# Four layer norms that centre on TensorE and read the deviations from the bank, and one RMS norm taken from the variance of the norm before it

## The chip, the core and the metric

The program runs on one core of a Trainium2 chip. Its five instruction streams are TensorE (PE; its weight loads are PEld), VectorE (DVE), ScalarE (ACT), GpSimd (POOL) and SyncE (SP). They run on their own and meet at semaphores. The metric is the time of one execution on the device in microseconds; less is better.

## The reference, cut to what matters

The input x is 2 sequences of 1024 tokens with 128 features, 2048 tokens in all. Two layers follow, each an attention-like block and a mixture of experts, and behind each block stands a residual and a layer norm:

```python
def _layernorm(x, axis=-1, eps=1e-05):
    m = jnp.mean(x, axis=axis, keepdims=True)
    v = jnp.var(x, axis=axis, keepdims=True)
    return (x - m) / jnp.sqrt(v + eps)

x = _layernorm(x + _L0_attn_ref(x, ...))      # state-space block
x = _layernorm(x + _L0_ffn_ref(x, ...))       # 64 routed experts, 8 chosen, and 2 shared ones
x = _layernorm(x + _L1_attn_ref(x, ...))      # two attentions
x = _layernorm(x + _L1_ffn_ref(x, ...))       # 8 experts, one chosen
```

Inside `_L1_attn_ref` each of the two attentions has an RMS norm of its own input ahead of it:

```python
def rmsnorm(x, w):
    return x * jax.lax.rsqrt(jnp.mean(x * x, axis=-1, keepdims=True) + EPS) * w     # EPS = 1e-06
x = x + global_latent_attn(rmsnorm(x, norm1_w), ...)
x = x + local_gqa_attn(rmsnorm(x, norm2_w), ...)
```

The first of these two RMS norms reads just what the second layer norm gave.

## The kernel before

The activations lie turned: 128 features on the partitions, 2048 tokens along the free axis, in four chunks of 512 (`X`, cut by `tok(c)`). All instructions stand in the order in which the code writes them, one stream for each engine, and each stream works strictly in that order. Nothing is moved by a scheduler; what sets the time is which semaphore each instruction waits for.

PSUM has eight banks of 128x512 f32, `bank[0]` to `bank[7]`. A norm over features is a sum over partitions, so PE does it, by a product with a 128x128 matrix whose entries are all 1/128 (`K_MEAN`). Five norms are made by three functions, `pe_norm`, `act_norm` and `dve_norm`, with an index k. k = 0 is the layer norm behind the state-space block, k = 1 that behind the first mixture, k = 2 the RMS norm ahead of the first attention, k = 3 the RMS norm ahead of the second one, and k = 4 the layer norm behind the attentions. (The last layer norm is made on rows, in the last mixture, and is not touched.)

A layer norm of four chunks goes so, each step for c = 0 to 3:

- PE (L281): the mean of chunk c into bank c; it waits for the residual of the chunk (made by DVE: L723 ahead of k = 0, L980 ahead of k = 1, L1454 ahead of k = 3 and 4).
- DVE (L319): the deviations, X minus bank c, into `dev` in SBUF.
- ACT (L300): the square of the deviations.
- PE (L285): the mean of the squares, the variance, into bank 4 + c. PE's stream has all four means ahead of the first variance.
- ACT (L304, L306): a table's guess of the reciprocal root, and its square. ACT's stream has all four squares ahead of the first guess.
- DVE (L310, L311): one Newton step on the guess. L310 reads the variance from its bank and one operand in SBUF, L311 reads two in SBUF.
- DVE (L328): the product of `dev` and the root, into X.

An RMS norm has neither mean nor deviations, squares X itself, and ends with L325, which multiplies X, the root and the weight into `xn`. Between dependent instructions of DVE stands a wait for the one before (`link`).

What follows each norm:

- Behind k = 0 comes the first mixture. PE has, in this order: the first three products of its shared experts (`dense_in(0)` to `dense_in(2)`, L798, all of chunk 0, into banks 0, 1, 2), the router's logits of all 16 token tiles (`logit`, L790, 8 tiles into bank 5 and 8 into bank 6), and then `dense_in(3)`, `dense_out(0)` (L809), `dense_in(4)`, `dense_out(1)` and so on, 16 of each. The products need `normed`, a count of the chunks that DVE has finished. ACT makes the silu between them (L913). POOL splits each finished chunk of X into two halves of lower precision (L233, L234).
- Behind k = 1 comes k = 2 at once, and behind it the first attention's projections: PE makes a latent of each chunk (L1185, 32 rows of output), ACT copies it (L1238), and when all four are there, PE makes the keys (L1198), the queries of chunk after chunk (L1201), and head norms (L1209); DVE turns them (L1283 to L1285). POOL copies each chunk of X (L1053).
- Behind k = 4 come the router of the last mixture (L1526) and the turning of X into rows.

A 128x512 product of f32 shows in the trace as two matmuls of 128x512, one for each half of its weights; a 128x128 tile of logits also as two.

The lines that the waits of the first mixture hang on:

```python
def dense_in(n):
    c, kb = dense1[n]
    pe.wait_ge(normed, c + 1)
    ...
    pe.matmul(bank[n % 3][:, :], w1_plain[:, kb], X[:, tok(c)], start=True, stop=True).then_inc(dense_up, 1)
def logit(h):
    for t in range(8 * h, 8 * h + 8):
        pe.wait_ge(normed, max(2, t // 4 + 1))
```

## Time and profile before

| | us |
|---|---|
| median of 3 runs | 769.77 |
| lowest and highest of them | 767.78, 772.67 |
| the profiled execution, its own time | 770.84 |
| the profiled execution, its span | 769.0 |

Busy in that span: PE 614.7 us (80%), DVE 492.9 (64%), ACT 407.6 (53%), PE's weight loads 336.6 (44%), POOL 119.8 (16%). Of the chain that ended last, 51% lies on PE, 25% on DVE, 7% is issue, 7% ACT, 4% DMA. The mean granted clock of TensorE is 0.894 of its full 2.4 GHz: it stands at one of two levels, 2.4 or 1.2 GHz, which the views show as 1.00 and 0.50, and the same matmul takes twice as long at the lower one.

The norms lie at 135 to 152 us (k = 0), 291 to 306 (k = 1), 302 to 316 (k = 2), 506 to 522 (k = 3) and 626 to 643 (k = 4). To read what a norm costs, follow the chain of waits through its stretch, and then look in the timeline at what each engine did beside it. The time outside the span, 770.84 less 769.0, holds the start and the end of the execution.

### The profile page before, as it was taken

Reading aid. Unit: us, or ns where it says so; the run is one execution under the profiler, and the core shown is the slowest. Engines: PE = TensorE matmul, PEld = TensorE weight load, DVE = VectorE, ACT = ScalarE, POOL = GpSimd, SP = SyncE. Lnnn points to the kernel's source line nnn. Section 1 sums busy time; section 2 is a strip of 40 time slices with the busy share of each in tenths; the row PEclk is TensorE's granted clock in tenths of the full one; section 3 lists DMA queues with packets and bytes.
Section 4 is the critical chain, followed back from the end, with each engine's and each line's share of the span. In section 5 each row is a group of like instructions: output and inputs, shape, how many; then the busy total and the mean of one; then the engine's idle time right before and its main releaser. Section 6 shows DMA issues by size and latency. Waiting matters only on the chain.

```text
span 769.0 us, 11971 instructions
## 1 busy us (share of the span) xinstructions
PE 614.7 (80%) x4592; PEld 336.6 (44%) x4592; DVE 492.9 (64%) x959; ACT 407.6 (53%) x562; POOL 119.8 (16%) x131
## 2 busy tenths in 40 slices
PE   3978996799999997767999899948599965068890
PEld 1437774445888873231222222213233325057770
DVE  8999999874887786685341752456714657006765
ACT  4720111554777777357999999942466524013330
POOL 0100000840000004020000000011200000733654
PEclk9997998989999998786999999977699976579995
DMA  5008003000000006036300000000462100262521
GB/s 192 0 3 163 12 4 121 5 0 1 1 0 1 1 2 268 0 113 209 118 1 1 29 29 1 20 8 14 156 204 92 36 21 5 71 226 67 176 96 34
DMA packets 33406, 48.06 MB, mean 62 GB/s; under 512 B 13885, under 2 KB 20029, under 8 KB 32541
## 3 DMA queue, kind: packets, MB, share of 16 engines
q1 hardware_dynamic: 29332, 36.19, 14.8%
q0 software_dynamic: 3632, 10.90, 4.1%
q8 instruction: 37, 0.61, 0.4%
q10 hardware_dynamic: 384, 0.20, 0.1%
q14 instruction: 21, 0.16, 0.1%
HBM read 34.74 MB, written 10.34 MB: 59 GB/s over the span
## 4 chain that ended last, share of the span: by engine, by line
PE 51%; DVE 25%; issue 7%; ACT 7%; DMA 4%; POOL 3%; SPq 2%; ACTq 0%; POOLq 0%; DVEq 0%
PE banks L1391 7%; PE banks L1372 6%; ACT work L1423 4%; PE banks L1558 4%; PE banks L239 4%; PE banks L240 4%; PE banks L241 4%; DVE work L311 3%; PE banks L1568 3%; PE banks L1368 2%; DVE work L310 2%; PE banks L809 2%; POOL x_sorted L1647 2%; PE banks L840 2%; PE banks L798 2%
## 5 line engine op out<-in xcount | busy, mean ns | idle before, releaser
L1423 ACT ACTIVATE work<-banks 128x1024 f32<-128x1024 f32 (+2 forms) x192 | 173.5, 952 | 36.1 <-PE banks L1372 34.8
L1372 PE MATMUL banks<-half 32*128 32x512 f32 (+2 forms) x384 | 89.5, 490 | 14.6 <-POOL half L1069 6.7
L1391 PE MATMUL banks<-work,arena 128*32 128x512 f32 (+2 forms) x768 | 97.2, 579 | 2.6 <-DVE work L1463 2.1
L1372 PEld LDWEIGHTS banks<-half 32*128 32x128 f32 x384 | 35.6, 186 | 110.9 <-ACT work L1423 83.5
L1463 DVE TENSOR_TENSOR work<-work,cst 128x1024 f32<-128x1024 f32 x32 | 38.2, 1223 | 55.5 <-ACT work L1423 55.5
L926 ACT ACTIVATE arena<-banks,w_m_b 128x512 f32<-128x512 f32 x64 | 44.1, 690 | 29.6 <-PE banks L241 29.6
L989 DVE TENSOR_TENSOR arena<-arena,banks 128x512 f32<-128x512 f32 x64 | 43.9, 688 | 18.9 <-ACT arena L926 18.5
L1434 DVE COPY arena<-banks 128x512 f32<-128x512 f32 (+2 forms) x40 | 23.4, 584 | 48.8 <-PE banks L1391 48.8
L239 PE MATMUL banks<-half 128*128 128x512 f32 x128 | 52.2, 408 | 1.2 <-DVE half L902 1.2
L240 PE MATMUL banks<-half 128*128 128x512 f32 x128 | 49.9, 390 | 0.0
L241 PE MATMUL banks<-half 128*128 128x512 f32 x128 | 49.9, 389 | 0.0
L1706 DVE SCALAR_TENSOR_TENSOR arena<-banks,arena 128x128 f32<-128x128 f32 x30 | 9.1, 347 | 54.5 <-PE banks L1578 39.6
L902 DVE TENSOR_TENSOR half<-arena,half 128x512 fp32r<-128x512 f32 x64 | 43.8, 685 | 0.2
L1607 ACT ACTIVATE arena<-banks 128x256 f32<-128x256 f32 x15 | 5.8, 384 | 69.8 <-PE banks L1546 69.8
L935 ACT ACTIVATE half<-arena 128x512 fp32r<-128x512 f32 x64 | 39.9, 623 | 2.1 <-DVE arena L989 2.1
L407 PE MATMUL banks<-xn,arena 128*128 128x512 f32 x64 | 30.7, 643 | 12.7 <-DVE arena L607 12.7
L1445 DVE RECIPROCAL arena<-arena 128x128 f32<-128x128 f32 (+2 forms) x32 | 30.3, 946 | 13.4 <-DMA arena<-arena 13.4
L1558 PE MATMUL banks<-arena 128*128 128x256 f32 x120 | 31.1, 406 | 6.2 <-ACT arena L1607 6.2
L548 ACT ACTIVATE work<-banks 128x512 f32<-128x512 f32 x8 | 4.8, 597 | 58.0 <-PE banks L458 58.0
L1656 POOL DMA_INDIRECT out<-arena x30 | 29.2, 974 | 35.0 <-DVE arena L1738 28.3
L454 PE MATMUL banks<-work,arena 32*32 32x64 f32 x512 | 23.7, 284 | 11.8 <-DVE arena L711 8.2
L1636 POOL DMA_INDIRECT arena<-in_experts,arena x15 | 14.7, 982 | 109.6 <-DVE arena L1688 97.6
(273 smaller groups left out, 1191.7 us busy)
## 6 DMA issues: line engine op xcount, KB each, us to landing
half<-q_parts SPq DMA_DIRECT2D x32, 256.0 KB, 3.9
q_parts<-half SPq DMA_DIRECT2D x16, 256.0 KB, 3.9
arena<-in_rope SPq DMA_DIRECT2D x2, 1536.0 KB, 8.4
arena<-arena SPq DMA_DIRECT2D x48, 64.0 KB, 2.1
half<-k_parts SPq DMA_DIRECT2D x16, 128.0 KB, 2.9
x_sorted<-in_empty SPq DMA_DIRECT2D x1, 1950.0 KB, 14.3
arena<-x_sorted SPq DMA_DIRECT2D x15, 130.0 KB, 3.9
w_m_w<-in_m_w SPq DMA_DIRECT2D x1, 1280.0 KB, 5.5
```

The lines of the kernel that those rows point to most:

```text
L239: pe.matmul(o, wh, xh, start=start, stop=False)
L240: pe.matmul(o, wh, xl, start=False, stop=False)
L241: return pe.matmul(o, wl, xh, start=False, stop=stop)
L902: eng.tensor_tensor(low, hidw[n % 3], high.bitcast(f32), SUB).then_inc(split_done, 1)
L926: act.activation(hid[(n + 1) % 3], bank[(n + 1) % 3][:, :], ACT.Silu, bias=m1_b1[:, kb:kb + 1])\
L935: act.activation(h_halves[m % 3][0], hidw[m % 3], ACT.Copy).then_inc(high_done, 1)
L989: dve.tensor_tensor(hidw[n % 3], hid[(n + 1) % 3], bank[spread_bank[n % 3]][:, :], MUL)\
L1372: ins = pe.matmul(bank[kv][:, 0:4 * w].rearrange("p (h q) -> p h q", h=4), k_rows[n][r, b, k0:k0 + 128], q_rows[r, b, :, q0:q0 + w], start ...
L1391: ins = pe.matmul(bank[4 + o % 2][32 * kv:32 * kv + 32, 0:4 * w], vt[n][:, tile, kv, :], p[:, kv % 2 * CH:kv % 2 * CH + 4 * w], start=(kt ...
L1423: act.activation(p, two[hp][:, :, 0:4 * w], ACT.Exp, scale=HD ** -0.5).then_inc(exp_done, 1)
L1463: dve.tensor_tensor(v, v, causal, MUL).then_inc(masked, 1)
L1558: ins = pe.matmul(bank[2 + 2 * (j % 2) + k // 2][:, SL * (k % 2):SL * (k % 2) + SL], w_slice[j % NW][:, 128 * k:128 * k + 128], xt[j % 2], ...
```

## The change

The matrix that takes the mean gets a companion, `K_CENTER`, the identity less 1/128, in the constants (128 columns more). A product with it gives the deviations themselves, so PE leaves them in bank c. DVE's subtraction goes. ACT squares the deviations from the bank, and DVE's last product (L328, now L329) reads them there. `dev` in SBUF is no more; its place holds `z0`, a second guess.

The RMS norm k = 2 goes as a stage. The layer norm's result is dev / sqrt(v + e), and the mean of its square is v / (v + e), so the RMS norm's result is dev / sqrt(v (1 + r) + e r), with e and r the two epsilons, times the weight. At k = 1 ACT makes a second guess from the same variance (scale `ONE_RMS`, bias `EPS_BOTH`) and its square, in `xn`, and DVE makes a second Newton step and a second product from the bank's deviations (now L334) straight into `xn`. PE's latents wait for `xn_ready`, a count of these.

Banks 0 to 3 are now read until each chunk is finished. So `dense_in(1)` and `dense_in(2)`, which write banks 1 and 2, wait for two and three finished chunks, where they waited for one, and `dense_out(0)`, which writes bank 3, for all four.

The core of the diff:

```diff
-K_MEAN, K_HEAD, K_ID, K_CAUS, K_BAND, K_MAGIC, K_N = 72, 200, 328, 456, 584, 712, 745
+K_MEAN, K_HEAD, K_ID, K_CAUS, K_BAND, K_MAGIC, K_CENTER, K_N = 72, 200, 328, 456, 584, 712, 745, 873
...
+    c[:, K_CENTER:K_CENTER + 128] = np.eye(128) - 1.0 / 128
...
-                    pe.matmul(bank[c][:, :], const(K_MEAN, 128), X[:, tok(c)], start=True, stop=True)\
+                    pe.matmul(bank[c][:, :], const(K_CENTER, 128), X[:, tok(c)], start=True, stop=True)\
                         .then_inc(mean_ready, 1)
...
-                    act.wait_ge(dev_ready, ln_index[k] * NCH + c + 1)
-                act.activation(sq[:, tok(c)], X[:, tok(c)] if rms else dev[:, tok(c)], ACT.Square)\
+                    act.wait_ge(mean_ready, ln_index[k] * NCH + c + 1)
+                act.activation(sq[:, tok(c)], X[:, tok(c)] if rms else bank[c][:, :], ACT.Square)\
...
+                act.activation(y0[:, tok(c)], bank[4 + c][:, :], ACT.Abs_reciprocal_sqrt, bias=eps[:, rms:rms + 1])\
+                    .then_inc(guess_in, 1)
+                if k == 1:
+                    act.activation(z0[:, tok(c)], bank[4 + c][:, :], ACT.Abs_reciprocal_sqrt,
+                                   bias=eps[:, 3:4], scale=ONE_RMS).then_inc(guess_in, 1)
+                act.wait_ge(guess_in, NCH * norm_index[k] + c + 1 + (NCH if k > 1 else c + 1 if k == 1 else 0))
                 act.activation(sq[:, tok(c)], y0[:, tok(c)], ACT.Square).then_inc(guess_ready, 1)
+                if k == 1:
+                    act.activation(xn_tok(c), z0[:, tok(c)], ACT.Square).then_inc(both_ready, 1)
...
-            if not rms:
-                for c in range(NCH):
-                    dve.wait_ge(mean_ready, ln_index[k] * NCH + c + 1)
-                    dve.tensor_tensor(dev[:, tok(c)], X[:, tok(c)], bank[c][:, :], SUB).then_inc(dev_ready, 1)
...
-                    dve.scalar_tensor_tensor(X[:, tok(c)], dev[:, tok(c)], -0.5, y, MUL, MUL).then_inc(normed, 1)
+                    dve.scalar_tensor_tensor(X[:, tok(c)], dev, -0.5, y, MUL, MUL).then_inc(normed, 1)
+                if k == 1:
+                    z = z0[:, tok(c)]
+                    dve.wait_ge(both_ready, c + 1)
+                    rsqrt_step(dve, z, xn_tok(c), bank[4 + c][:, :], EPS_BOTH / ONE_RMS, 3.0 / ONE_RMS)
+                    dve.scalar_tensor_tensor(xn_tok(c), dev, norm_w[:, 0:1], z, MUL, MUL).then_inc(xn_ready, 1)
...
             def dense_in(n):
                 c, kb = dense1[n]
-                pe.wait_ge(normed, c + 1)
+                pe.wait_ge(normed, max(c, min(n, 2)) + 1)
...
                 if n == 0:
                     pe.wait_ge(late_in, 16)
-                if kb == KB1 and c == 2:
                     pe.wait_ge(normed, NCH)
...
-                pe.wait_ge(normed, NCH * (2 + n) + c + 1)
+                pe.wait_ge(normed if n else xn_ready, NCH * 2 * n + c + 1)
...
             for n in range(2):
-                pe_norm(pe, 2 + n, True)
+                if n:
+                    pe_norm(pe, 3, True)
```

Two places of the order show what moved; the line numbers are those of each kernel's own code. DVE, end of k = 1 and start of k = 2 in the kernel before (the last chunk of the one, then the weight's factor and the first chunk of the other):

```order
L310 SCALAR_TENSOR_TENSOR work<-banks,work 128x512
L311 SCALAR_TENSOR_TENSOR work<-work 128x512
L328 SCALAR_TENSOR_TENSOR X<-work 128x512
L315 TENSOR_SCALAR half_norm_w<-w_norm_w 128x2
L310 SCALAR_TENSOR_TENSOR work<-banks,work 128x512
L311 SCALAR_TENSOR_TENSOR work<-work 128x512
L325 SCALAR_TENSOR_TENSOR xn<-X,half_norm_w,work 128x512
```

DVE after the change, the whole first chunk of k = 1, with the residual ahead of it (L986):

```order
L986 TENSOR_TENSOR X<-X,banks 128x512
L320 TENSOR_SCALAR half_norm_w<-w_norm_w 128x1
L321 TENSOR_SCALAR half_norm_w<-w_norm_w 128x1
L315 SCALAR_TENSOR_TENSOR work<-banks,work 128x512
L316 SCALAR_TENSOR_TENSOR work<-work 128x512
L329 SCALAR_TENSOR_TENSOR X<-banks,work 128x512
L315 SCALAR_TENSOR_TENSOR xn<-banks,xn 128x512
L316 SCALAR_TENSOR_TENSOR work<-xn,work 128x512
L334 SCALAR_TENSOR_TENSOR xn<-banks,half_norm_w,work 128x512
```

The four subtractions ahead of the steps are gone, and the three instructions that k = 2 had for a chunk stand behind the three of k = 1 for the same chunk.

PE at the same place, before (L854 ends the mixture; L281 means, L285 variances, L1185 latents):

```order
L854 MATMUL banks<-half,w_m_b 128x512
L281 MATMUL banks<-X,cst 128x512 x4
L285 MATMUL banks<-work,cst 128x512 x8
L1185 MATMUL banks<-xn,w_g_down 32x512 x4
L1198 MATMUL banks<-arena,w_g_kv 32x512 x8
```

and after the change (L860, L283, L287, L1191 and L1204 are the same lines):

```order
L860 MATMUL banks<-half,w_m_b 128x512
L283 MATMUL banks<-X,cst 128x512 x4
L287 MATMUL banks<-work,cst 128x512 x4
L1191 MATMUL banks<-xn,w_g_down 32x512 x4
L1204 MATMUL banks<-arena,w_g_kv 32x512 x8
```

Four of the eight products with `K_MEAN` are gone, those of k = 2. Nothing else of PE's order moved.

## Rows read from the trace of the kernel before

**Rows 1.** Chain of waits, 138 to 159 us: start us, us, engine, tile, line, count.
```profile
138.86 0.70 DVE work L319
...
151.02 0.99 DVE X L328
...
152.05 1.97 PE banks L790 x8
...
158.98 0.86 PE banks L809 x2
```
**Rows 2.** Groups by line, 134 to 153 us: busy us, mean ns | idle before, releaser.
```profile
L328 DVE SCALAR_TENSOR_TENSOR X<-work 128x512 f32<-128x512 f32 x4 | 3.9, 979 | 0.1
L311 DVE SCALAR_TENSOR_TENSOR work<-work 128x512 f32<-128x512 f32 x4 | 3.8, 956 | 0.1
...
L285 PE MATMUL banks<-work,cst 128*128 128x512 f32 x8 | 3.6, 592 | 0.0
...
L310 DVE SCALAR_TENSOR_TENSOR work<-banks,work 128x512 f32<-128x512 f32 x4 | 2.7, 681 | 1.9 <-ACT work L306 1.9
```
**Rows 3.** Timeline, 138 to 154 us: start us, us, engine, line, operation, count [idle before].
```profile
138.66 3.60 PE L285 MATMUL banks<-work,cst 128*128 128x512 f32 x8
...
140.12 0.67 ACT L304 ACTIVATE work<-banks,eps 128x512 f32<-128x512 f32 x1
...
142.93 0.98 DVE L328 SCALAR_TENSOR_TENSOR X<-work 128x512 f32<-128x512 f32 x1
...
146.71 1.95 PE L790 MATMUL banks<-w_r_w,X 128*128 128x64 f32 x16
...
153.81 2.02 PE L798 MATMUL banks<-X,w_m_w 128*128 128x512 f32 x2
```
**Rows 4.** Stretches: length, busy PE, PEld, DVE, ACT, POOL (instructions), granted clock, DMA, GB/s.
```profile
154.00:158.60 4.60, 4.60 (x7) 1.94 (x7) 4.53 (x19) 0.94 (x2) 4.44 (x5) 0.50 0.00 0
...
308.80:316.20 7.40, 3.89 (x9) 0.45 (x8) 7.06 (x11) 3.97 (x7) 0.00 (x0) 1.00 0.00 0
...
319.00:325.80 6.80, 6.80 (x15) 2.25 (x8) 3.59 (x6) 0.63 (x1) 0.00 (x0) 0.50 0.00 0
...
522.00:527.20 5.20, 5.20 (x18) 1.49 (x19) 1.30 (x2) 0.00 (x0) 1.27 (x1) 0.50 0.00 0
635.20:639.90 4.70, 2.12 (x16) 1.94 (x16) 4.54 (x7) 4.06 (x6) 0.00 (x0) 1.00 0.00 0
639.90:644.00 4.10, 3.16 (x14) 3.07 (x15) 2.68 (x4) 0.00 (x0) 0.00 (x0) 0.50 0.00 0
```
**Rows 5.** Timeline, 297 to 317 us, k = 1 and k = 2.
```profile
297.26 0.69 DVE L310 SCALAR_TENSOR_TENSOR work<-banks,work 128x512 f32<-128x512 f32 x1 [1.93 <-ACT work L306]
...
305.48 0.16 DVE L315 TENSOR_SCALAR half_norm_w<-w_norm_w 128x2 f32<-128x2 f32 x1
...
307.56 0.69 DVE L310 SCALAR_TENSOR_TENSOR work<-banks,work 128x512 f32<-128x512 f32 x1 [1.92 <-ACT work L306]
...
316.16 1.04 PE L1185 MATMUL banks<-xn,w_g_down 128*32 128x512 f32 x2 [1.07 <-DVE xn L325]
```
**Rows 6.** Groups by line, 291 to 306 us.
```profile
L311 DVE SCALAR_TENSOR_TENSOR work<-work 128x512 f32<-128x512 f32 x4 | 2.8, 692 | 0.1
```
**Rows 7.** Chain of waits, the keys of the first and of the second attention.
```profile
317.88 2.58 PE banks L1198 x16
...
522.00 3.67 PE banks L1198 x16
```
**Rows 8.** Timeline, 631 to 633 us, k = 4.
```profile
631.53 3.60 PE L285 MATMUL banks<-work,cst 128*128 128x512 f32 x8
...
632.99 0.67 ACT L304 ACTIVATE work<-banks,eps 128x512 f32<-128x512 f32 x1
```
**Rows 9.** DMA issues, 0 to 24 us: KB, us from issue to landing.
```profile
cst<-in_consts SPq DMA_DIRECT2D x1, 372.5 KB, 3.4
```
**Rows 10.** Timeline, 0 to 24 us: DVE's first reader of the constants.
```profile
9.03 2.35 DVE L605 TENSOR_TENSOR work<-arena,cst 128x2112 f32<-128x2112 f32 x1
```

More of the change, by code:

```diff
@@ L39 @@
 EPS_LN, EPS_RMS = 1e-5, 1e-6
+EPS_BOTH, ONE_RMS = EPS_LN * EPS_RMS, 1.0 + EPS_RMS
 MAGIC = 12582912.0
@@ L185, in build @@
         work = sb("work", [128, 4 * T + 256])
-        dev, sq, y0 = (work[:, n * T:(n + 1) * T] for n in range(3))
+        z0, sq, y0 = (work[:, n * T:(n + 1) * T] for n in range(3))
         wts = {name: sb("w_" + name, list(dram[name].shape)) for name in dram
@@ L191, in build @@
         bank = [two[i // 2][:, i % 2, :] for i in range(8)]
-        eps = sb("eps", [128, 3])
+        eps = sb("eps", [128, 4])
         ssm_bias = sb("ssm_bias", [128, MH])
@@ L263, in build @@
         mean_ready = sem("mean_ready")
-        dev_ready = sem("dev_ready")
+        both_ready, xn_ready, guess_in = sem("both_ready"), sem("xn_ready"), sem("guess_in")
         square_ready = sem("square_ready")
@@ L301, in act_norm @@
+                act.activation(sq[:, tok(c)], X[:, tok(c)] if rms else bank[c][:, :], ACT.Square)\
                     .then_inc(square_ready, 1)
             for c in range(NCH):
-                act.wait_ge(var_ready, NCH * k + c + 1)
-                link(act, act.activation(y0[:, tok(c)], bank[4 + c][:, :], ACT.Abs_reciprocal_sqrt,
-                                         bias=eps[:, rms:rms + 1]))
+                act.wait_ge(var_ready, NCH * norm_index[k] + c + 1)
+                act.activation(y0[:, tok(c)], bank[4 + c][:, :], ACT.Abs_reciprocal_sqrt, bias=eps[:, rms:rms + 1])\
+                    .then_inc(guess_in, 1)
@@ L306, in act_norm @@
+                if k == 1:
+                    act.activation(z0[:, tok(c)], bank[4 + c][:, :], ACT.Abs_reciprocal_sqrt,
+                                   bias=eps[:, 3:4], scale=ONE_RMS).then_inc(guess_in, 1)
+                act.wait_ge(guess_in, NCH * norm_index[k] + c + 1 + (NCH if k > 1 else c + 1 if k == 1 else 0))
                 act.activation(sq[:, tok(c)], y0[:, tok(c)], ACT.Square).then_inc(guess_ready, 1)
-        def rsqrt_step(dve, guess, guess_sq, square, eps_value):
+                if k == 1:
+                    act.activation(xn_tok(c), z0[:, tok(c)], ACT.Square).then_inc(both_ready, 1)
@@ L310, in rsqrt_step @@
+        def rsqrt_step(dve, guess, guess_sq, square, eps_value, three=3.0):
             link(dve, dve.scalar_tensor_tensor(guess_sq, square, eps_value, guess_sq, ADD, MUL))
-            link(dve, dve.scalar_tensor_tensor(guess, guess_sq, 3.0, guess, SUB, MUL))
+            link(dve, dve.scalar_tensor_tensor(guess, guess_sq, three, guess, SUB, MUL))
         def dve_norm(dve, k, rms):
-            if k == 2:
-                link(dve, dve.tensor_scalar(norm_w, wts["norm_w"][:, :], -0.5, None, MUL))
@@ L316, in dve_norm @@
-            if not rms:
-                for c in range(NCH):
-                    dve.wait_ge(mean_ready, ln_index[k] * NCH + c + 1)
-                    dve.tensor_tensor(dev[:, tok(c)], X[:, tok(c)], bank[c][:, :], SUB).then_inc(dev_ready, 1)
+            if k == 1:
+                dve.tensor_scalar(norm_w[:, 0:1], wts["norm_w"][:, 0:1], -0.5 * ONE_RMS, None, MUL)
+                link(dve, dve.tensor_scalar(norm_w[:, 1:2], wts["norm_w"][:, 1:2], -0.5, None, MUL))
             for c in range(NCH):
-                dve.wait_ge(guess_ready, NCH * k + c + 1)
-                y = y0[:, tok(c)]
+                dve.wait_ge(guess_ready, NCH * norm_index[k] + c + 1)
+                y, dev = y0[:, tok(c)], bank[c][:, :]
@@ L594, in dve_tables @@
         def dve_tables(dve):
-            for n, v in enumerate((EPS_LN, EPS_RMS, 1.0)):
+            for n, v in enumerate((EPS_LN, EPS_RMS, 1.0, EPS_BOTH)):
                 dve.memset(eps[:, n:n + 1], v)
@@ L1524, in pe_moe2 @@
             for t in range(NT):
-                pe.wait_ge(normed, NCH * 4 + t // 4 + 1)
+                pe.wait_ge(normed, NCH * 3 + t // 4 + 1)
                 ins = pe.matmul(bank[4][:, 8 * t:8 * t + 8], X[:, 128 * t:128 * t + 128], r2w[:, :],
@@ L1789, in _ @@
             for n in range(2):
-                act_norm(act, 2 + n, 1)
+                if n:
+                    act_norm(act, 3, 1)
                 act_proj(act, n)
@@ L1804, in _ @@
             for n in range(2):
-                dve_norm(dve, 2 + n, 1)
+                if n:
+                    dve_norm(dve, 3, 1)
                 dve_proj(dve, n)
```

14 lines of the change are left out of this document (6 added, 8 removed).

## The prediction, made before the changed kernel was run

> **What bounds the kernel now.** I read the page first. PE is busy for 80% of the span and holds half of the chain of waits, DVE a quarter, and the granted clock averages 0.894. That says nothing of the norms, which are some 60 us of 769. So I took three views of each norm: the chain, to see which wait ends last; the timeline, to see what each engine did beside it; and short stretches with their granted clock, since PE works in bursts there.
>
> At k = 0 the chain leaves PE for the last subtraction (138.86, 0.70 us) and goes over ACT to DVE, which it does not leave until the fourth chunk is done at 152.01 [rows 1]. PE's eight variance halves begin at 138.66, right behind the means [rows 3], so PE, and not the subtraction, sets the pace of the first three chunks. From the fourth chunk the chain goes to PE, eight logit halves of 1.97 us, and on into the shared experts' products without a gap [rows 1]. There the reader should see the clock: the first three products run from 154.02 (152.05 + 1.97) to 158.98, 4.96 us, at 0.50 [rows 1, 4], where one takes 0.86 at full clock.
>
> At k = 1 and 2 DVE is the bound of both norms (297.26 to 305.48, and 307.56 to 316.1), with an exchange between ACT and PE of 2 us between them [rows 5].
>
> **The change, term by term.** Sums are against the profiled execution (770.84 us, span 769.0). It stands 1.07 us above the median, inside the spread of the three runs.
>
> *The subtraction.* Twelve instructions go (4 each at k = 0, 1, 4). At k = 0 the first variance leaves PE at 138.66 + 0.43 + 0.59 = 139.68 [rows 2, 3], where 0.43 is the pitch of the eight halves, (3.60 - 0.59) / 7. ACT reads it only at 140.12 [rows 3], behind its fourth square. With squares from the bank, the fourth no longer waits for DVE, and ACT reads at 139.72. So the whole removal is worth 0.40 us here, and the rest of it lay beside PE. At k = 4: variance at 631.53 + 1.02 = 632.55, read at 632.99 [rows 8], so -0.4 again.
>
> *The bank as source.* At k = 0 POOL is splitting X and weights beside DVE. L328 and L311, both inputs in SBUF, take 979 and 956 ns; L310, one input in a bank, takes 681 [rows 2]. Undisturbed, L311 takes 692 [rows 6]. The new last product has L310's form, so I take 681: 4 x 0.30 = -1.2. The fourth chunk ends at 152.01 - 0.4 - 1.2 = 150.4. Chunks one, two and three end at 143.2, 145.6 and 148.0 (before: 143.91 and then 2.70 apart [rows 1, 3]). The Trainium skill ("VectorE: DVE Perf Modes", section "The TRN2 errata") gives an operation that reads PSUM 62 cycles of 0.96 GHz more than one that reads SBUF; an estimate from that page is +1.0 us for the 16 products on the path. By that the sum would be 1.0 us higher. The rows have 681 ns against 692 and do not bear it out.
>
> *The added waits.* Queued behind `dense_in(1)` and `dense_in(2)` on PE are all 16 logit tiles, then the shared experts; behind these wait ACT's silu and DVE's routing. Before, PE did three products and eight tiles while DVE worked on the second and third chunk. Now the third product cannot start before 148.0 + 0.1, and 32 logit halves follow it.
>
> - If the clock holds: the product 0.86, the tiles 2 x 1.95 [rows 3], so `dense_in(3)` starts at 152.9 instead of 153.81 [rows 3], -0.9. The shared products then run at 0.86 from their start, a further -(4.96 - 3 x 0.86) = -2.4. ACT's exponential, which needs the logits, stands between the silus and gives some of that back; I keep -3.0.
> - If the clock has fallen by 148: the product takes 1.7. Eight halves hold PE from 152.05 to 153.81 at half clock [rows 1, 3], 1.76, so 32 take 7.0, and `dense_in(3)` starts at 156.9: +3.1. From there the clock stays at half for as long as before, 4.6 us [rows 4].
>
> Which of the two? PE's work would be one product of 0.9 us in each 2.4 us, from the end of the variances (138.66 + 8 x 0.43 = 142.1) to 148. The nearest rows disagree. Behind the variances of k = 4 PE worked 2.12 of 4.7 us, in bursts of logits, and the clock was at half from 639.9 on; behind those of k = 2 came latents of 1.04 us, 2.1 us apart, and it stayed at 1.00 to 316.2 [rows 4, 5]. Mine are sparser than the bursts that kept the clock, so I take the fall, +3.1. The ends are -3.3 and +4.2 (a clock that rises 6.8 us after it fell, as in 319.0 to 325.8, and not after 4.6, costs up to half the difference, 1.1 us, more).
>
> *The second norm folded into the first.* Four squares, four variances, a table load and the 2 us exchange go; on ACT four guesses and four squares move into k = 1. One guess of 0.6 us stands ahead of the first square, so DVE starts at 297.26 - 0.4 + 0.6 = 297.5. Its 24 instructions then run in one piece. DVE needed 8.3 us for k = 1 (to the end of L328, under L315) and 8.55 for k = 2 [rows 5]; together 16.85, so the last `xn` is there at 314.3 instead of 316.1: -1.8. ACT has four activations of some 0.65 us for a chunk, DVE 4.2 us, so ACT is covered. POOL's copies still wait for the X product alone.
>
> But PE loses its work in this stretch. Before, the variances of k = 2 raised the clock, and the latents ran at 1.00 [rows 4]. Now a latent comes every 4.2 us, and I take half clock: the last latent 1.9 instead of 1.04 [rows 5], the keys 3.67, as where they ran at half, instead of 2.58 [rows 7]. That is +0.9 and +1.1, so +0.2 in all, with the first queries at half clock as before. Against that, the half clock before lasted to 325.8, 7.9 us after the keys began; at the second attention it lasted 5.2 us from the keys' start [rows 4, 7]. With the keys at 316.9 the rise would come at 322.1 to 324.8, 1.0 to 3.7 us earlier, and half of that comes back: 0.5 to 1.9. I take 0.9 and so -0.7, with ends -1.8 and +0.2.
>
> *Nothing.* 64 KB more of constants: at 3.4 us for 372.5 KB [rows 9] up to 0.6 us, and DVE reads them first at 9.03 [rows 10], some 4 us after they land. One more memset and one more 128x1 product lie where DVE waits anyway. k = 3 keeps its instructions.
>
> Sum: k = 0 +3.1 (with its -0.4 and -1.2 inside), k = 1 and 2 -0.7, k = 4 -0.4: **+2.0**. On the median: **771.8 us**. A measurement of this kernel tells about 1% (7.7 us) from no change, so this is no change.
>
> **Rivals.**
>
> *A, the clock holds at k = 0.* -3.0 - 0.7 - 0.4 = -4.1: 765.7. For it: the bursts of 308.8 to 316.2 kept full clock [rows 4]. Against it: 635.2 to 639.9, and bursts that are sparser now. The Trainium skill ("TensorE: Matmul & The Clock Gate", section "Why this matters for your kernels") asks only that no single idle gap between bursts reaches a limit, which is longer than the 1.2 to 1.5 us here; by that rule A would be the case. The fall at 639.9 came with all gaps together at 2.6 of 4.7 us, so the trace speaks against it as the only condition.
>
> *S, half clock to the end of the first attention's projections, slower than before.* Place: the stretch from 317 on, which now starts from a PE that has been nearly idle for 16 us. Price: three query products of four halves and three head norms of two, 18 halves at 0.43 us more each, +7.7, most of it on the chain. It decides if PE's clock has not risen within 8 us of the first keys. 771.8 + 7.7 = 779.5. For it: nothing but the long idleness; against it: the second attention's projections began at half clock as well, and it rose after 5.2 us [rows 4].
>
> *P, reads of a bank cost more when PE or ACT work in others.* At 0.065 us for each of 16 products, 772.8. Against it: L310 in rows 2.
>
> **How the numbers follow.** Forecast 58%, A 27%, P 8%, S 7%. The range takes the forecast with its ends (k = 0 up to +4.2, k = 1 and 2 from -1.8 to +0.2: 770.7 to 773.8, and some 1.7 us for the draw of three runs) and A (with its ends, 764.3 to 766.6, and the same draw). It leaves out S and the lower part of A: 765 to 775.5. The forecast's own range is 769 to 775.5. Faster by over 1% (under 762.1) needs A with every term at its low end and a low draw of the runs: 6%. Slower by over 1% (over 777.5) is S: 7%. Within 1%: 87%.
>
> **What would show each step.** In the trace after: L316 above 0.9 and L329 at 0.68 to 0.70 in the first norm; ACT's first guess 0.4 us earlier against the variances; the second `dense_in` behind the second chunk, and the clock at 0.50 through the logits (A: 1.00); the last `xn` 1.8 us earlier against the residual of k = 1, latents and keys at 0.50. A time under 764 would say that the clock holds or that more than DVE's chain was waiting; one over 777, that half clock lasts where I had it rise.

## The result, and the profile after

The changed kernel takes **768.24 us** in the median (763.99 to 776.12), the kernel before, run beside it, 771.28 (767.05 to 773.93), 20 runs each; the ratio is 0.9958, 95% interval 0.9939 to 0.9978. That is 3.2 us less (1.7 to 4.7) where the forecast was 2.0 us more. The difference is under the 1% that the chances call no change, but in these runs its sign is settled; its size is not, as twelve later runs of the same kernel (again_1, below) gave 0.9984 (0.9952 to 1.0017). (The ratios leave out the runs of a kernel that lie over 1.5% above its fastest, here 775.63 and 776.12 us, and three runs of centre_only below; with all 20 runs here the means lie 2.4 us apart.) The layer norms that the change touches are three, k = 0, 1 and 4, where the title says four.

The profiled execution has 768.6 us and a span of 766.8 us, 2.2 us less than that of the kernel before. The two must not be subtracted stage by stage from the start: the first norm begins at 136.90 us instead of 135.23, though nothing ahead of it was changed but the constants. So each stage is timed here from its own first centring (or mean) product. In the timeline of the first norm (start, duration, engine, line, out<-in, shapes, count, idle time before and what ended it) the reader sees this:

```profile
136.90 3.60 PE L283 MATMUL banks<-X,cst 128*128 128x512 f32 x8
140.34 3.60 PE L287 MATMUL banks<-work,cst 128*128 128x512 f32 x8
141.40 0.69 ACT L303 ACTIVATE work<-banks,eps 128x512 f32<-128x512 f32 x1 [0.26 <-PE banks L287]
145.94 1.95 PE L805 MATMUL banks<-X,w_m_w 128*128 128x512 f32 x2 [2.00 <-DVE X L329]
148.22 1.72 PE L805 MATMUL banks<-X,w_m_w 128*128 128x512 f32 x2 [0.33 <-DVE X L329]
150.59 1.12 PE L805 MATMUL banks<-X,w_m_w 128*128 128x512 f32 x2 [0.65 <-DVE X L329]
151.55 3.68 PE L797 MATMUL banks<-w_r_w,X 128*128 128x64 f32 x32
155.06 1.08 PE L805 MATMUL banks<-X,w_m_w 128*128 128x512 f32 x2
155.98 1.02 PE L815 MATMUL banks<-arena 128*128 128x512 f32 x2
```

ACT's first guess starts 1.06 us after the first variance product; before it was 140.12 - 138.66 = 1.46 [rows 3]. The second and third dense product wait for DVE, and the logits follow the third. But the 32 logit halves take 3.68 us, full clock, and the products of the shared experts behind them come 0.92 and then 0.86 us apart, where the kernel before ran 4.96 us of them at half clock [rows 1, 4]. (A half is one of the two matmuls that the trace shows for a product, each with a weight load of its own; what each load carries no view shows.) The stretches with their granted clock (start, end and length; busy time of PE, PEld, DVE, ACT, POOL; PEclk; DMA) show when the clock was down:

```profile
138.50:146.00 7.50, 5.50 (x14) 2.19 (x12) 3.15 (x4) 6.33 (x12) 6.92 (x8) 1.00 0.00 0
146.20:149.20 3.00, 2.67 (x3) 0.62 (x3) 2.90 (x5) 2.23 (x3) 2.92 (x3) 0.50 0.00 0
149.60:158.60 9.00, 8.35 (x44) 5.63 (x44) 8.76 (x25) 2.86 (x4) 8.68 (x9) 1.00 0.00 0
303.20:323.30 20.10, 12.33 (x26) 2.31 (x26) 12.60 (x19) 4.39 (x8) 1.82 (x3) 0.50 0.01 6
```

It did fall with the dense products, as forecast, but it was back before the logits. The two products at half clock cost nothing here, since PE waited for DVE behind each (0.33 and 0.65 us). The last row belongs to the second norm: half clock from 303 to 323.5, from the second latent on through the keys and the first query products. The timeline there:

```profile
297.35 0.69 DVE L315 SCALAR_TENSOR_TENSOR work<-banks,work 128x512 f32<-128x512 f32 x1 [5.51 <-ACT work L309]
301.65 1.04 PE L1191 MATMUL banks<-xn,w_g_down 128*32 128x512 f32 x2 [3.81 <-DVE xn L334]
313.32 0.75 DVE L334 SCALAR_TENSOR_TENSOR xn<-banks,half_norm_w,work 128x512 f32<-128x512 f32 x1
314.13 1.91 PE L1191 MATMUL banks<-xn,w_g_down 128*32 128x512 f32 x2 [2.24 <-DVE xn L334]
316.71 3.64 PE L1204 MATMUL banks<-arena,w_g_kv 32*32 32x512 f32 x16 [0.68 <-ACT arena L1244]
```

The groups by line in the first norm (busy us, mean ns) answer to [rows 2]: the last product now has one input in a bank.

```profile
L316 DVE SCALAR_TENSOR_TENSOR work<-work 128x512 f32<-128x512 f32 x4 | 4.6, 1150 | 0.1
L329 DVE SCALAR_TENSOR_TENSOR X<-banks,work 128x512 f32<-128x512 f32 x4 | 2.8, 692 | 0.1
L315 DVE SCALAR_TENSOR_TENSOR work<-banks,work 128x512 f32<-128x512 f32 x4 | 2.7, 683 | 5.0 <-ACT work L309 5.0
```

### The profile page after: what moved, and what is told of

Read it like the earlier page. It is cut to its first block, busy times and chain, and to the rows that moved or that the text cites. A ratio compares the mean times of both kernels' runs of the same rounds, so it can differ in the third digit from the quotient of the medians.

```text
span 766.8 us, 11939 instructions
## 1 busy us (share of the span) xinstructions
PE 610.0 (80%) x4584; PEld 332.1 (43%) x4584; DVE 483.8 (63%) x949; ACT 403.5 (53%) x557; POOL 118.9 (16%) x131
## 4 chain that ended last, share of the span: by engine, by line
PE 52%; DVE 24%; issue 7%; ACT 7%; DMA 4%; POOL 3%; SPq 2%; ACTq 0%; POOLq 0%; DVEq 0%
PE banks L1397 7%; PE banks L1378 6%; ACT work L1429 4%; PE banks L1564 4%; PE banks L241 4%; PE banks L242 4%; PE banks L243 4%; DVE work L316 3%; PE banks L1574 3%; PE banks L1374 2%; POOL x_sorted L1653 2%; PE banks L846 2%; PE banks L815 2%; DVE work L315 2%; PE banks L283 2%
## 5 line engine op out<-in xcount | busy, mean ns | idle before, releaser
L1552 PE MATMUL banks<-cst,arena 128*128 128x128 f32 x30 | 6.3, 296 | 32.7 <-DMA arena<-x_sorted 32.7
```

## The experiments

Every run left a profile, so each also shows the stages of one execution. The table is what the sections below draw on, in us. "Fourth chunk" (the end of DVE's last product in it), "logits" and `dense_in(3)` (its start) belong to the first norm, the first and third counted from the start of its first centring product; "k = 0 to 1" is from there to the first centring product of the second norm; "last query" is the start of the last query product of the first attention, from that second point.

| kernel | fourth chunk | logits take | `dense_in(3)` | k = 0 to 1 | last query |
|---|---|---|---|---|---|
| before | 16.77 | 7.31 | 18.59 | 155.77 | 43.24 |
| before_again | 17.40 | 7.97 | 19.22 | 155.98 | 42.41 |
| fold_only | 17.71 | 7.97 | 19.53 | 156.14 | 42.86 |
| waits_only | 17.39 | 6.93 | 23.03 | 160.02 | 42.50 |
| waits_filled | 16.92 | 3.68 | 18.76 | 154.89 | 44.49 |
| changed | 16.00 | 3.68 | 18.16 | 153.91 | 42.41 |
| again_1 | 15.66 | 3.68 | 17.83 | 153.60 | 42.55 |
| again_2 | 15.07 | 3.68 | 17.38 | 153.50 | 42.38 |
| again_3 | 15.75 | 3.68 | 17.92 | 153.66 | 42.30 |
| again_4 | 15.47 | 3.68 | 17.77 | 153.90 | 43.61 |
| centre_only | 15.31 | 3.68 | 17.62 | 153.72 | 41.25 |
| centre_again | 14.79 | 3.68 | 17.09 | 153.20 | 41.85 |
| fill_second | 14.92 | 6.93 | 21.34 | 158.63 | 39.38 |
| fill_first | 15.63 | 3.68 | 17.79 | 153.56 | 42.37 |
| after_slow | 20.35 | 6.93 | 25.40 | 162.68 | 43.30 |
| early | 13.60 | 3.68 | 15.77 | 151.51 | 41.01 |
| early_filled | 13.72 | 3.68 | 15.89 | 151.65 | 37.76 |

(In the kernel before, before_again and fold_only the logits include waits for the third and fourth chunk.)

### The parts of the change alone

**waits_only**: the kernel before with the waits of the change.

```
             def dense_in(n):
                 c, kb = dense1[n]
-                pe.wait_ge(normed, c + 1)
+                pe.wait_ge(normed, max(c, min(n, 2)) + 1)
```

> The kernel before with one thing of the change: dense_in(1) and dense_in(2) wait for the second and third chunk of the first norm; subtraction, source of the products and the norm of k = 2 as before. Theory 1 (the fall of the clock at k = 0 is short: half clock from the first dense product on for some 3.4 us, back at full before the logits): the third dense product starts behind the third chunk, 32 logit halves take 3.7 us at full clock, dense_in(3) starts about 19.0 us after the centring products begin (18.6 in the kernel before), and the shared experts then run at full clock; the time is 0 to 2 us under the kernel before. Theory 2 (the forecast: half clock from the first dense product until after the logits): the logits take 7.0 us, dense_in(3) starts some 22.9 us after the start of the centring products, and the time is 3 to 5 us over the kernel before.

Ratio to the kernel before 1.0031 (1.0006 to 1.0056), some 2.4 us more. That is less than the 3 to 5 us of theory 2, but the trace has its course nearly to the number, `dense_in(3)` at 23.03. PE's timeline:

```profile
146.10 1.10 PE L798 MATMUL banks<-X,w_m_w 128*128 128x512 f32 x2 [1.51 <-DVE X L328]
149.00 1.13 PE L798 MATMUL banks<-X,w_m_w 128*128 128x512 f32 x2 [1.81 <-DVE X L328]
152.00 2.07 PE L798 MATMUL banks<-X,w_m_w 128*128 128x512 f32 x2 [1.87 <-DVE X L328]
153.87 6.93 PE L790 MATMUL banks<-w_r_w,X 128*128 128x64 f32 x32
```

Its stretch behind that fall, at 0.50 through logits and the first shared products:

```profile
150.40:163.80 13.40, 11.80 (x38) 9.01 (x39) 9.25 (x24) 1.14 (x2) 11.69 (x13) 0.50 0.00 0
```

So the mechanism that the forecast feared exists: k = 0 to 1 takes 160.02 us, 4.1 more than in the three profiles with the old waits (155.96 on average). Theory 1 fell for this execution. The twelve runs reach from 769.77 us at a mean clock of 0.901 to 776.63 at 0.884, and the profiled one, 776.09, is the second slowest, so some may have escaped the fall; how many, one profile can't say. DVE's groups by line in the first norm show why its chunks come 3.0 us apart: of the two instructions with both inputs in SBUF the last product takes 1.64 us in three chunks of four.

```profile
L328 DVE SCALAR_TENSOR_TENSOR X<-work 128x512 f32<-128x512 f32 x4 | 5.6, 1400 | 0.1
L311 DVE SCALAR_TENSOR_TENSOR work<-work 128x512 f32<-128x512 f32 x4 | 2.8, 692 | 0.1
```

**centre_only** and **centre_again** (the same kernel twice): everything of the change but the folded norm; **fold_only**: the folded norm, with the subtraction kept.

```
 centre_only, against the kernel before:
-    pe.matmul(bank[c][:, :], const(K_MEAN, 128), X[:, tok(c)], ...)
+    pe.matmul(bank[c][:, :], const(K_CENTER, 128), X[:, tok(c)], ...)
-    dve.tensor_tensor(dev[:, tok(c)], X[:, tok(c)], bank[c][:, :], SUB).then_inc(dev_ready, 1)
-    dve.scalar_tensor_tensor(X[:, tok(c)], dev[:, tok(c)], -0.5, y, MUL, MUL)
+    dve.scalar_tensor_tensor(X[:, tok(c)], bank[c][:, :], -0.5, y, MUL, MUL)
 (squares from the bank, and the waits of dense_in and dense_out, as in the change)

 fold_only, against the changed kernel:
-    const(K_CENTER, 128)
+    const(K_MEAN, 128)
+    dve.tensor_tensor(devs[:, tok(c)], X[:, tok(c)], bank[c][:, :], SUB).then_inc(dev_ready, 1)
-    y, dev = y0[:, tok(c)], bank[c][:, :]
+    y, dev = y0[:, tok(c)], devs[:, tok(c)]
 (squares from devs, dense_in with its old waits, z0 in another place)
```

> The centring half of the change alone (centring matrix, squares and last products from the bank, the added waits); the norm of k = 2 stays a norm of its own as before. Theory 1 (short fall): k = 0 gives about -1.9 us as in the profiled run of the changed kernel, k = 1 and k = 4 give -0.4 each: 2 to 3 us under the kernel before. Theory 2 (half clock through the logits costs 3.1 us, and the gain of the whole change comes from the folded norm): 2 us over the kernel before. Logits at full clock (32 halves in 3.7 us) by theory 1, 7.0 us by theory 2.

> The other half alone: the norm of k = 2 is scaled from the variance of k = 1, while the mean is taken off by DVE as before (deviations in SBUF) and dense_in has its old waits. Theory 1: the second half is worth what the forecast gave it less the subtraction that stays, -0.3 us, inside +1 and -1.5 us of the kernel before. Theory 2 (the gain of the whole change is in the folded norm): 4 us or more under the kernel before. The last xn comes 1.4 us earlier against the residual of k = 1, latents and keys run at half clock in both.

> The centring half alone once more. If the folded norm is worth what the prediction gave it (-0.7 us against the kernel before, of which -0.4 is the subtraction that this kernel drops as well), the last query product comes 42.5 to 43 us after the start of k = 1 and the time is 0 to 1 us over the changed kernel. If the first look at centre_only was the usual case (variances of k = 2 that keep the clock up to the keys), it comes at 41 to 41.5, and the time is that of the changed kernel or 1 us less: folding then brings nothing. Its first norm is one more look at that of the changed kernel: dense_in(3) at 17.4 to 18.2 or at 21 to 22 us.

Ratios 0.9964 (0.9931 to 0.9996), centre_again 0.9978 (0.9954 to 1.0002), fold_only 0.9974 (0.9952 to 0.9997). In time the halves can't be told from each other; 4 us or more in the folded norm is excluded; fold_only's -2.0 us (-3.7 to -0.2) reaches beyond the -0.3 expected, but its last query (42.86 against 43.16 on average) does not. centre_again's time, 1.5 us over the changed kernel's by the ratios, is that of neither of its two cases, though its last query is that of the second. The traces part them: the centring half has the whole gain at k = 0 (153.2 and 153.7 against 155.8 to 156.1), fold_only has none there. At k = 1 and 2 the centring half alone has its last query at 41.25 and 41.85, *earlier* than the changed kernel (42.3 to 43.6). In both profiles the latents come every 2.1 us and the keys ran at full clock (in centre_again the last two latents did not), as PE's timeline in centre_only shows:

```profile
317.49 1.05 PE L1181 MATMUL banks<-xn,w_g_down 128*32 128x512 f32 x2 [1.07 <-DVE xn L322]
319.21 1.92 PE L1194 MATMUL banks<-arena,w_g_kv 32*32 32x512 f32 x16 [0.68 <-ACT arena L1234]
```

The folded norm has the last latent start 1.46 us earlier (23.31 against 24.77 after the start of k = 1, in both profiles) and then pays more than that in clock: its keys take 3.64 us where these take 1.92, and with the clock held (fill_second, below) its last query comes at 39.38. These are two profiles against five, and the timed runs don't resolve 1 us.

### The clock held up

Spare products, whose output nothing reads, keep PE busy. **waits_filled** and **fill_first** have them in the first norm, of waits_only and of the changed kernel; **fill_second** in the second norm of the changed kernel.

```
+    for again in range(REPEAT if c == NCH - 1 else 0):   # 2 in fill_first and waits_filled (k = 0), 3 in fill_second (k = 1)
+        pe.matmul(bank[4 + c][:, :], const(K_MEAN, 128), sq[:, tok(c)], start=True, stop=True)
     (the variance product of the chunk, as before)
 behind dense_in(0) and dense_in(1) (1 product in fill_first, 2 in waits_filled),
 behind each of the first three latents (3 in fill_second):
+    pe.matmul(bank[4][:, :], const(K_MEAN, 128), cst[:, 0:CH], start=True, stop=True)
```

> The kernel before with the added waits alone, as in waits_only, but with PE kept busy through the first norm: the fourth variance product is made three times into the same bank, and two spare products into a free bank stand behind dense_in(0) and dense_in(1). If the loss of waits_only is the clock (logits at half clock in 6.93 us, half clock on into the shared experts), the clock now stays at full, the 32 logit halves take 3.7 us, dense_in(3) starts 19.2 to 19.8 us after the centring products begin instead of 23.0, and the time is 2 us under to 1 us over the kernel before, some 4 us under waits_only. If the loss is the waiting of PE itself, the spare products change nothing: 2 to 3 us over the kernel before.

> The changed kernel with PE kept busy in the first norm: the fourth variance product is made three times into the same bank, and one spare product into a free bank stands behind dense_in(0) and behind dense_in(1). Theory 1: the clock stays at full from the centring products to the logits; since PE waits for DVE there in any case, dense_in(3) starts no more than 0.5 us earlier than in the profiled run of the changed kernel (18.2 us after the start of the centring products), and the time is 0 to 1 us under it. Theory 2: full clock through the logits takes away what the half clock cost, 6 us under the changed kernel. A third possibility: in a part of the executions the half clock does reach the logits; then the median falls by 1 to 3 us and the slow end of the runs (772 to 773 us) goes away.

> The changed kernel with PE kept busy in the second norm: the fourth variance product of k = 1 is made four times into the same bank, and three spare products into a free bank stand behind each of the first three latents; the first norm is as in the changed kernel. By the forecast's price of the half clock (last latent +0.9, keys +1.1, and the first query products behind them): latents at 1.04, keys at 2.6 us, the last query product 2.5 to 4 us earlier against the start of k = 1 (42.4 us in the changed kernel), and the time 2 to 4 us under the changed kernel. If DVE's rotations bound the projections whatever the clock, it is 0 to 1 us. Its first norm is one more look at that of the changed kernel: dense_in(3) at 17.6 to 18.2 us if the logits keep full clock, at 22 if not.

waits_filled: clock 1.00 all through the first norm, `dense_in(3)` 4.3 us earlier than in waits_only, k = 0 to 1 in 154.89 instead of 160.02. The stretch with its granted clock:

```profile
138.00:164.00 26.00, 24.72 (x81) 12.34 (x80) 20.87 (x53) 16.66 (x23) 25.09 (x23) 1.00 0.00 0
```

So in the profiles the loss of waits_only is the clock and not the waiting. Of the 5.1 us in this stage up to 0.5 us is a shorter chain, as DVE's chunks came 2.7 us apart here and the fourth ended at 16.92 instead of 17.39. The ratio, 1.0006 (0.9983 to 1.0029), is inside what was expected against the kernel before, but only 1.9 us under waits_only, where some 4 were expected, and the two intervals overlap: the timed runs alone don't settle it. The profiled execution gave back more than a microsecond in the second norm (last query 44.49).

fill_first: 0.9948 (0.9923 to 0.9972) against the changed kernel's 0.9958, 766.18 to 769.18 in seven runs; `dense_in(3)` at 17.79, as in the changed kernel without spare products. Holding the clock there buys nothing that the profile shows, which is theory 1 (0.8 us by the ratios, of 0 to 1). Whether it prevents the long half clock can't be said from seven runs.

fill_second: 0.9934 (0.9909 to 0.996), and 42.4 becomes 39.38 at the last query product, 3.0 us as expected. In time it is 1.9 us under the changed kernel by the ratios, at the edge of the 2 to 4 expected, and the intervals overlap. Its *first* norm, where it does not differ from the changed kernel, is the surprise. PE's timeline there, and the stretch at half clock:

```profile
143.75 1.10 PE L811 MATMUL banks<-X,w_m_w 128*128 128x512 f32 x2 [1.34 <-DVE X L335]
145.89 1.13 PE L811 MATMUL banks<-X,w_m_w 128*128 128x512 f32 x2 [1.05 <-DVE X L335]
148.13 2.07 PE L811 MATMUL banks<-X,w_m_w 128*128 128x512 f32 x2 [1.11 <-DVE X L335]
149.99 6.93 PE L803 MATMUL banks<-w_r_w,X 128*128 128x64 f32 x32
```

```profile
148.20:161.60 13.40, 13.40 (x40) 9.61 (x41) 8.56 (x24) 1.73 (x3) 12.50 (x13) 0.50 0.00 0
```

Here is the forecast's course in full: down at the third dense product, up only behind the next 13.4 us, logits at half clock; k = 0 to 1 takes 158.63. The same instructions in again_1, PE's bursts no closer together, ran at full clock throughout (again PE's timeline, and the stretch with its granted clock):

```profile
145.19 1.10 PE L805 MATMUL banks<-X,w_m_w 128*128 128x512 f32 x2 [1.67 <-DVE X L329]
147.47 1.12 PE L805 MATMUL banks<-X,w_m_w 128*128 128x512 f32 x2 [1.18 <-DVE X L329]
149.84 1.12 PE L805 MATMUL banks<-X,w_m_w 128*128 128x512 f32 x2 [1.24 <-DVE X L329]
150.80 3.68 PE L797 MATMUL banks<-w_r_w,X 128*128 128x64 f32 x32
```

```profile
137.00:162.00 25.00, 20.31 (x70) 10.09 (x68) 16.80 (x35) 15.82 (x22) 23.10 (x23) 1.00 0.00 0
```

### The same kernels again, and a slower chain

**again_1 to again_4** are the changed kernel, **before_again** the kernel before, all unaltered. **after_slow** makes DVE's chunks in the first norm longer:

```
+                if k == 0:
+                    dve.tensor_tensor(z0[:, tok(c)], sq[:, tok(c)], sq[:, tok(c)], MUL)
```

> The changed kernel once more, unaltered, for another profiled execution of its first norm and more timed runs. If the half clock through the logits (fill_second: dense_in(3) 21.3 us after the start of the centring products, the fourth dense product and all logits at half clock) comes in some executions and not in others (the first profile of the changed kernel: 18.2 us, the logits at full clock), the profiles of again_1 and again_2 show one of these two values and nothing between, and the timed runs lie in two heaps some 5 us apart, most of them in the lower one. If the spare products of fill_second had brought it, both show 17.6 to 18.2 us.

> The changed kernel unaltered, one more look at its first norm: dense_in(3) at 17.6 to 18.2 or at 21 to 22 us after the start of the centring products, as in again_1.

> The changed kernel unaltered, one more look at its first norm. If the half clock through the logits is the rarer case (one of five looks so far), dense_in(3) starts 17.4 to 18.2 us after the centring products begin and the second norm begins 153.5 to 153.9 us after the first; if the prediction's case is as frequent as it said, 21 to 22 and 158.6 us.

> The changed kernel unaltered, one more look at its first norm, as in again_3.

> The kernel before once more, unaltered: one more look at its first norm. In its first profile and in fold_only the clock falls 15.3 to 16.6 us after the start of the means, when the logits are at work, and rises 7 us later; if that is its usual course, dense_in(3) starts 18.6 to 19.5 us after the start and the first norm with the experts takes 155.8 to 156.2 us (153.6 to 153.9 with the clock at full in the changed kernel).

> The changed kernel with one more product of DVE (128x512, both inputs in SBUF, its output not used) ahead of each chunk's last product in the first norm, so that the chunks come some 3.1 us apart instead of 2.37, as far apart as in waits_only. Theory 1 (what holds the clock is how close the chunks follow on each other; the added waits are harmless only because the bank as source shortens the chunk): the clock falls with the dense products and stays at half through the logits, which take 7 us; dense_in(3) starts some 24 to 25 us after the centring products begin (18.2 in the changed kernel), and the time is 5 to 7 us over the changed kernel. Theory 2 (the fall is a matter of how the clock's changes happen to fall in one execution): only the chain itself, 4 x 0.7 to 1.0 us, is added; dense_in(3) starts at about 21, the logits take 3.7 us, and the time is 2 to 3.5 us over the changed kernel.

All four repeats, both profiles of the centring half and the first profile have their logits in 3.68 us; fill_second alone has 6.93. That is one in eight profiles of this first norm. The twelve timed runs of again_1 lie in two heaps as expected (seven at 765.8 to 769.9, five at 772.9 to 775.4; ratio 0.9984, 0.9952 to 1.0017), and the mean clock is lower in the upper heap, 0.877 to 0.883 against 0.889 to 0.893. But a longer half clock anywhere would do that, and the upper heap may not be put down to this stage: again_2, at 773.79 us, had full clock there and was late already when its first norm began (140.34 us; 135.2 to 139.0 in the others). How often the long half clock comes stays open beyond "one in eight profiles".

after_slow: 1.006 (1.0034 to 1.0086), 7.9 us over the changed kernel by the ratios, where theory 1 had 5 to 7. The added product took 1.64 us beside POOL, so the chunks came 3.6 us apart and not 3.1, and the clock was down from the first dense product through the logits, as theory 1 has it. Not all of the 7.9 us is the clock: the fourth chunk ends 5.0 us later than in the changed kernel (20.35 against 15.37 on average), and the logits take 3.25 us more. The stretch behind the fall:

```profile
145.70:165.90 20.20, 17.11 (x44) 10.23 (x44) 16.06 (x33) 3.87 (x6) 15.91 (x16) 0.50 0.00 0
```

All its twelve runs lie between 774.1 and 780.1. Together: with chunks 3.0 and 3.6 us apart the long half clock came in both profiles (waits_only, after_slow); with chunks 2.0 to 2.4 apart in one of eight. In time, waits_only (1.0031) and the centring half (0.9964 and 0.9978), which share the waits, lie 4 to 5 us apart with separate intervals; some 0.8 us of it is, by the forecast, the subtraction at the two other norms. So the shorter chunk, and not the waits alone, makes the difference at k = 0. It does not decide alone: fill_second fell with chunks 2.2 us apart, and what tips one execution and not the next stays open.

### A faster order

**early** and **early_filled** change the order on PE and ACT in the changed kernel: the variance of a chunk right behind the centring of the next, and a chunk's guesses ahead of the later squares. early_filled has spare products as well (one behind `dense_in(0)` and `dense_in(1)`, the last variance of k = 1 twice, three behind the first three latents).

```
+            centred(0)
+            centred(1)
             for c in range(NCH):
+                variance(c)
+                if not rms and c + 2 < NCH:
+                    centred(c + 2)
 ACT:
+            square(0)
+            square(1)
             for c in range(NCH):
                 (guesses of chunk c and the square of the first)
+                if c + 2 < NCH:
+                    square(c + 2)
```

> The changed kernel with another order on PE and ACT in the norms: PE makes the variance of a chunk right behind the centring of the next one instead of behind all four, ACT goes on to a chunk's guesses before it squares the later chunks; in addition the spare products of fill_first (one each) and fill_second. DVE's chains then start 1.7 us earlier in k = 0, 1 and 4, each bounded by DVE from there on. Expected: dense_in(0) at 7.2 us after the centring products begin (9.0 in the changed kernel), dense_in(3) at 16.1 to 16.5, the first latent 1.7 us earlier; the time 5 to 9 us under the changed kernel. If PE's or ACT's new order costs DVE a wait in each chunk, the gain is under 2 us.

> The order of early_filled without any spare product, to part the two. If DVE's earlier start is the gain and the clock only a smaller part, 3 to 6 us under the changed kernel: dense_in(0) at 7.2 to 7.5 us after the start of the centring products, dense_in(3) at 16 to 17 us, or at 20 us where the clock falls before the logits; the latents at half clock, the last query product 40.6 us after the start of k = 1 (37.8 in early_filled). If the gain of early_filled came from its spare products, 0 to 2 us under the changed kernel.

early: **0.9893** (0.986 to 0.9927); early_filled: **0.9858** (0.981 to 0.9906), medians 763.68 and 762.48 (six runs each), faster than both kernels: 5.0 and 7.7 us under the changed one by the ratios, as expected (3 to 6, 5 to 9). `dense_in(0)` comes at 7.45 instead of 9.03, and k = 0 to 1 takes 151.5 and 151.7, 2 us less than in the changed kernel at full clock. In early the last query comes 1.6 us earlier and the first routing product of k = 4 1.8 us earlier (7.45 us after the start of k = 4, for 9.23 on average); the three make 5.5 us in this one profile. Here early needs no spare product, those of early_filled count at k = 1: last query 37.76 against 41.01. Between the two the ratios don't decide, as their intervals overlap.

## Why the forecast was wrong, step by step

- **The failing step: "so I take the fall, +3.1" at k = 0.** The branch was the wrong one for most executions. Rival A (27%) had the logits at full clock, and so they were in seven of eight profiles: k = 0 to 1 takes 153.2 to 153.9, against 155.8 to 156.1 in three profiles of the old first norm, -2.3 on average where A had -3.0. The branch that I took was priced well: 158.63 in fill_second is +2.7 for +3.1, waits_only has `dense_in(3)` 0.1 us from the time expected with it. What was missed is that the same instructions take either course from one execution to the next, so that this term is a mixture and no single number. The reading of rows 4 was too thin for a choice: the fall at 639.9 came with bursts of another kind 2.05 us apart, and dense products 2.3 us apart kept full clock in again_1.
- **How the fall went.** In the profiled run the clock did fall by 148 (146.0), but it rose at 149.5. That it lasts through the logits to 156.9 and 4.6 us beyond had no row behind it: this is over 13 us, and none of its rows at 0.50 is longer than 6.8. Such a stretch does come (13.4 us in fill_second), but not in the usual execution.
- **The subtraction, -0.4:** right to the digit, 1.06 against 1.46 us from variance to guess in every profile with the order of either kernel.
- **The bank as source, -1.2:** the sign was right, the size a little short, because the profile that I read was the mildest of five with the old chain. There, and in waits_filled, the last product took 0.98 us in all chunks; in before_again, fold_only and waits_only three of four took 1.64 and the chunks came 3.0 us apart. The fourth chunk ended at 17.24 on average (16.77, 16.92, 17.40, 17.71, 17.39) and now ends at 15.37 (eight profiles), -1.87 with the subtraction in it, against the -1.6 forecast. L329 takes 0.692 us from the bank, as L311 does undisturbed from SBUF [rows 6]; rival P is out. The Trainium skill ("VectorE: DVE Perf Modes", section "The TRN2 errata") has a read of PSUM cost more than one of SBUF; the rows here show no difference.
- **k = 1 and 2, -0.7:** the parts came as priced (last `xn` 23.25 us after the start of k = 1, 313.32 + 0.75 - 290.82, for 25.1 before; the last latent 1.91 us for 1.9, the keys 3.64 for 3.67), and the last query product averages 42.65 in five profiles of the changed kernel against 43.16 in four of the old form, -0.5. But the ranges overlap (42.30 to 43.61, 42.41 to 44.49), and without waits_filled's 44.49 the difference is 0.1, so this term is not measured. Nor was its split what I thought: the centring half alone reaches 41.25 and 41.85, and the folded norm 39.38 where its clock was held. So in these few profiles folding gave back in PE's clock all that it gained on DVE, and rather more.
- **k = 4, -0.4:** the first routing product comes 9.23 us after the start of k = 4 on average (8.07 to 9.77, eight profiles of the new form), and 9.74 in five of the old one (8.45 to 10.14), -0.5, in ranges that overlap.
- **The base.** The 769.77 us were three runs; 20 gave 771.28. The forecast of 771.8 was read from a base 1.5 us low. That the measured 768.24 lies inside the range of 765 to 775.5 is no merit of the mechanism: the range took in both courses of the clock, and the low base hid part of the error.

The sum with the measured terms is -2.3 in seven of eight cases and +2.7 in one, -1.7 on average, then -0.5 and -0.5: -2.7 us, against -3.2 (-1.7 to -4.7) timed. As the last two terms are within the scatter of the profiles, the agreement bears on the first alone.

## What to carry to other kernels

Where PE's bursts are far enough apart for its clock to go either way, price both courses as a mixture and take several profiles before choosing: one profile shows one draw. Shortening the chain that paces the bursts can be worth more through the clock than through its own length, and folding work away from PE can cost there what it saves on another engine. Before removing instructions, see whether the order across chunks makes the first one wait for all: making the first chunk's variance and guesses early gained some 5 us more, where the whole change gave 3.

## What the runs showed of the hardware

The same program at the same place had full clock (again_1 to again_4), half clock for some 3.4 us (first profile) or for 13.4 us (fill_second). In fill_second the clock fell though PE stood idle for 1.34, 1.05 and 1.11 us at a time, no longer than in again_1 (1.67, 1.18, 1.24), which kept it. The Trainium skill ("TensorE: Matmul & The Clock Gate", section "Why this matters for your kernels") names an idle gap between bursts, longer than any of these, as what to avoid so that throughput does not drop; in fill_second the clock fell without such a gap, so staying under it was not enough here.

A DVE instruction with both inputs in SBUF took 0.69 us or, beside POOL's splitting, up to 1.64, and of a chunk's two such instructions it was often one that paid: L328 in waits_only (1.64, with L311 at 0.69), the added product in after_slow (1.64, with L316 at 0.69). In the first profile of the kernel before both paid (0.96 and 0.98 on average). One with an input in a bank stayed at 0.68 to 0.69 beside POOL (L315 and L329 in the changed kernel, whose only one with both inputs in SBUF, L316, took 1.01 and once 1.56 in the first profile).

The start of the first norm lies anywhere from 135.2 to 140.3 us, at a granted clock that differs ahead of it (up to 135 us it is 0.94 in fill_second, which starts at 135.37, and 0.87 in again_2, at 140.34). In the five profiles of the changed kernel this is the largest part of the spread, and the kernel before has it as well (135.23 and 137.96).
